# Causal attention and an fp4 feed-forward on one core: unrolled attention, two-bank exponentials, paired sums, numerators stored turned by DMA

### What is the reference?

```python
xn = layernorm(x)                                  # ln_g, ln_b
q, k, v = split(xn @ w_qkv.T + b_qkv)              # 8 x 16 x 1024 x 16
scores = where(causal, q @ k.T / sqrt(16), -inf)
probs = softmax(scores / 0.1) * clip(sigmoid(xn @ w_ent.T + b_ent), 0.1, 2.0)
x = layernorm(x + ((probs @ v) @ w_out.T + b_out) * 0.1)
h = silu(fp4_linear(x, w_gate)) * fp4_linear(x, w_up)      # 704 wide; fp4 in blocks of 16
return layernorm(x + fp4_linear(h, w_down))
```

### What was edited?

- The attention stage's hardware loop is gone: all 32 groups are written out.
- Scores go into two slots of two banks each. One exponential covers two banks: two heads of a 512- or 384-wide step, four heads of a narrower one (20 units a group instead of 48 exponentials).
- The numerators of two steps are computed together, six times a group.
- The pieces are packed into whole banks (38 a group); all of them use the masked reduction with the sign turned, so the negated maxima come out directly. GpSimd splits them into three bf16 parts ahead of the turn, TensorE turns all three in one bf16 matmul, and ScalarE copies the result.
- The turned numerators are no longer turned back: `oT` goes by DMA into `attn`, which now holds features on partitions, and the sums by DMA to memory. Once a batch the sums are loaded packed, VectorE inverts them, they are stored, loaded spread over the features, and GpSimd multiplies them in.
- The feed-forward stage drops its turn of `attn`; ScalarE copies it to `aT` in one instruction. The last batch is normalised there.
- The feed-forward weights are quantised in 7 parts instead of 28.

```diff
-WSTEPS = NG * (B - 1)
+WSTEPS = B - 1
...
+def units_of_group():
+    out = []
+    for s, (_, _, _, w) in enumerate(STEPS):
+        out += [(s, (0, 1)), (s, (2, 3))] if 2 * w > QUAD else [(s, (0, 1, 2, 3))]
+    return out
+SETS = [(s, s + 1) for s in range(0, NSTEP, 2)]
+EARLY = 10
+BESIDE = [2, 1, 2, 1, 3, 2, 1, 1, 2, 1, 2, 2, 2, 2, 2, 2, 2, 2, 3, 3]
+TURN_SLOT = 3
...
-        MX = [c.enter_context(nc.psum_tensor(f"mx{k}", [P, QUAD], F32)) for k in range(BANKS)]
-        ST = [c.enter_context(nc.psum_tensor(f"st{k}", [P, QUAD], F32)) for k in range(BANKS)]
+        MX = [c.enter_context(nc.psum_tensor(f"mx{k}", [P, QUAD], F32)) for k in range(BANKS)]
+        ST = c.enter_context(nc.psum_tensor("st", [P, SLOTS, 2, QUAD], F32))
...
+                def scatter(G, qc):                        # SyncE
+                    b, g = divmod(G, NG)
+                    row = 64 * (g % 2)
+                    sp.wait_ge(o_ready, 2 * G + qc + 1)
+                    for j in range(GH):
+                        sp.dma_start(turned_quad(attn[row + HD * j:row + HD * (j + 1)], quad(b, qc), g // 2),
+                                     oT[32 * j:32 * j + HD, qc]).then_inc(o_out[qc], 16)
+                    sp.dma_start(sums_d[G * GH:(G + 1) * GH, qc * QUAD:(qc + 1) * QUAD], oT[HD::32, qc]
+                                 ).then_inc(o_out[qc], 16)
...
+                for G in range(NGROUP):                    # SyncE
+                    b, k = divmod(G, NG)
+                    if G:
+                        scatter(G - 1, 1)
+                    for chunk in chunks(G)[:1]:
+                        load_inverse(i, *chunk)
+                    if 0 < G and G + 1 < NGROUP:
+                        load_values(G + 1)
+                    if G and G - 1 + NG < NGROUP:
+                        sp.wait_ge(pv_done, NSET * G)
+                        load_packed(sp, env, b + (k + NG - 1) // NG, (k + NG - 1) % NG)
+                    scatter(G, 0)
+                    if b and k == 0:
+                        load_sums(b - 1)
+                    if G + 1 < NGROUP:
+                        maxima(G + 1)
+                    if b and k == 0:
+                        store_inverse(b - 1)
...
-                def turn_sums(b, k, qc, last=False):       # TensorE
-                    pe.wait_ge(o_ready, groups(b, k, 2, qc + 2))
-                    pe.wait_ge(attn_ready, groups(b, k, 2, qc + 1))
-                    pe.wait_ge(mT_ready, groups(b, k, 1, qc + (0 if last else 1)))
-                    for t in range(TT):
-                        mm = pe.transpose(MISC[:, t * P:(t + 1) * P], oT[:, qc, t * P:(t + 1) * P], ident[:])
-                    mm.then_inc(oT_ps, 1)
+                def turn_maxima(G):
+                    pe.wait_ge(parts_ready, G + 1)
+                    if G + 1 < NGROUP:
+                        pe.wait_ge(piece_max, (G + 1) * NOPS + OPS_TO[TURN_AT - BANKS + 1])
+                    pe.matmul(MX[TURN_AT % BANKS][0:MROWS * GH * KT, 0:P], mparts[:].rearrange("p r c -> p (r c)"),
+                              identb[:], start=True, stop=True).then_inc(mT_ps, 1)
...
+                for G in range(NGROUP):                    # TensorE
+                    for u, (s, _) in enumerate(UNITS):
+                        to, es = beside(G, u)
+                        for e in es[:1]:
+                            piece(to, e)
+                        scores(G, u)                       # waits for exp_done of the unit two before
+                        for e in es[1:]:
+                            piece(to, e)
+                        if G + 1 < NGROUP and u == NUNIT - EARLY + TURN_SLOT - 1:
+                            turn_maxima(G + 1)
+                        if u + 1 == UNITS_TO[s] and s == SETS[SET_OF[s]][-1]:
+                            if SET_OF[s]:
+                                sums_of(G, SETS[SET_OF[s] - 1])
+                            elif G:
+                                sums_of(G - 1, SETS[-1])
...
+                    act.activation(pt[:, s % RING, heads[0]:heads[-1] + 1, 0:w], unit(u), ACT.Exp,
+                                   scale=EXP_SCALE).then_inc(exp_done, 1)
...
+                    ch.link(pool.tensor_copy(mparts[:, 0], src))                               # GpSimd
+                    ch.link(pool.tensor_tensor(mrest[:, 0], src, mparts[:, 0], ALU.subtract))
+                    ch.link(pool.tensor_copy(mparts[:, 1], mrest[:, 0]))
+                    ch.link(pool.tensor_tensor(mrest[:, 1], mrest[:, 0], mparts[:, 1], ALU.subtract))
+                    pool.tensor_copy(mparts[:, 2], mrest[:, 1]).then_inc(parts_ready, 1)
...
+                    pool.wait_ge(inv_in, 16 * (i + 1))
+                    pool.tensor_tensor(dst, dst, rs[:], ALU.mult).then_inc(normed, 1)
...
-                        red = dve.tensor_reduce(dst, src, X, ALU.max)
+                        mask = future[:, 2 * QUAD - w:] if k0 + w == P * (qt + 1) else future[:, 0:w]
+                        dve.tensor_tensor_reduce(out=masked[:, bank_of(e), at:at + w], in0=MX[bank_of(e)][:, at:at + w],
+                                                 in1=mask, scale=-1.0, scalar=-MASKED, op0=ALU.add, op1=ALU.min,
+                                                 accum_out=mneg[:, G % 2, k0 // QUAD, j, qt:qt + 1]
+                                                 ).then_inc(piece_max, 1)
...
-                        if t == TT - 1 and has(n, 3):      # TensorE, feed-forward
-                            turn_attn(n + 3)
...
+                    act.activation(aT[:], attn[:, bass.ds(TT * m, TT)].rearrange("p t h -> p (t h)"), ACT.Copy
+                                   ).then_inc(aT_ready, 1)
...
+                dve.wait_ge(sums_in, 16 * B)               # VectorE, feed-forward, ahead of its loop
+                dve.reciprocal(sums[:], sums[:]).then_inc(sums_inv, 1)
```

More of the change, by code:

```diff
@@ L24 @@
 NG = NH // GH
+NGROUP = B * NG
 KT = S // P
@@ L103, in build @@
     v_d = nc.dram_tensor("v_gated", [B, P, KT, H], F32, kind="Internal").ap()
+    sums_d = nc.dram_tensor("sums", [B * NH, S], F32, kind="Internal").ap()
+    inv_d = nc.dram_tensor("inverse_sums", [B * NH, S], F32, kind="Internal").ap()
     ctx = ExitStack()
@@ L114, in build @@
         identb = sb("identb", [P, P], BF16)
-        future = sb("future", [P, QUAD], BF16)
+        future = sb("future", [P, 2 * QUAD], BF16)
         attn = sb("attn", [P, TOK // P, H])
         wraw = sb("wraw", [P, WCOLS])
+        sums = sb("packed_sums", [P, P])
+        o_out = [sem(f"o_out{qc}") for qc in range(2)]
+        sums_in, sums_inv, inv_out = sem("sums_in"), sem("sums_inv"), sem("inv_out")
         env = dict(locals())
@@ L486, in attention @@
     wraw = env["wraw"]
[L487 to L493, removed]
+    qk_d, v_d, sums_d, inv_d = (env[k] for k in ("qk_d", "v_d", "sums_d", "inv_d"))
+    attn, identb, future, sums = (env[k] for k in ("attn", "identb", "future", "sums"))
+    SLOTS, VRING = 2, 2
     with ExitStack() as c:
@@ L550, in attention, with part, chunks @@
         W_DMAS = 5
-        W_SCALES, W_SIZE, W_ROUND = 3, 5, 6
-        def part(b, k):
-            return None if isinstance(b, int) else b * NG + (k - 1)
+        O_DMAS = GH + 1
+        W_GROUP, W_SCALES, W_SIZE, W_ROUND = 2, 0, 6, 8
+        INVERT_AT = 15
+        def part(G):
+            return G // NG if G % NG == W_GROUP and G // NG < WSTEPS else None
+        def chunks(G):
+            b, k = divmod(G, NG)
+            return [(b - 1, k - 1, qc) for qc in range(2)] if b and k in (1, 2) else []
         def blocks(v):
@@ L562, in spread, with beside, bank, unit @@
             return v.rearrange("p (n o) -> p n o", o=1).to_broadcast([P, WB, BLOCK])
[L564 to L594, removed]
+        def beside(G, u):
+            ahead, slot = divmod(u + EARLY, NUNIT)
+            to = G + ahead + 1
+            return (to, range(SLOT_AT[slot], SLOT_AT[slot + 1])) if to < NGROUP else (None, range(0))
+        def bank(u, j):
+            s, heads = UNITS[u]
+            w, i = STEPS[s][3], j - heads[0]
+            per = max(1, QUAD // w) if len(heads) == GH else 1
+            return ST[:, u % SLOTS, i // per, i % per * w:(i % per + 1) * w]
+        def unit(u):
+            s, heads = UNITS[u]
+            w = STEPS[s][3]
+            if len(heads) < GH:
+                return ST[:, u % SLOTS, :, 0:w]
+            return ST[:, u % SLOTS].rearrange("p a c -> p (a c)")[:, 0:GH * w].rearrange("p (j w) -> p j w", j=GH)
+        def quad(b, qc):
+            return slice(b * KT + TT * qc, b * KT + TT * qc + TT)
         with nc.Block() as block:
@@ L599, in _, with load_values @@
             def _(sp):
[L600 to L612, removed]
+                def load_values(G):
+                    if G:
+                        sp.wait_ge(v_spread, G)
+                    b, g = divmod(G, NG)
+                    sp.dma_start(vraw[:], v_d[b, :, :, g * GH * HD:(g + 1) * GH * HD]).then_inc(v_in, 16)
@@ L613, in maxima @@
```

(152 more changed lines are left out.)

364 lines of the change are left out of this document (152 added, 212 removed).

### What did one profiled run look like?

How to read it: one execution, slowest core, us unless ns; L and a number is a source line. 1 busy time by engine, 2 the same in 40 slices (tenths; PEclk the granted TensorE clock), 3 DMA queues, 4 the chain that set the end, 5 groups by cost and what they waited for, 6 DMA issues and landing times. The chain is left out here.

```text
span 1980.3 us, 39956 instructions
## 1 busy us (share of the span) xinstructions
PE 1860.0 (94%) x10820; PEld 989.0 (50%) x10820; DVE 1532.2 (77%) x4649; ACT 1046.5 (53%) x2217; POOL 553.5 (28%) x589
## 2 busy tenths in 40 slices
PE   7999869999999999999999999968999999999997
PEld 3555324343434344344343444345777777777765
DVE  5665658979878888788787888337888888888875
ACT  3555226767767666667676667733333433443331
POOL 4777600000000000000000000024555555455543
PEclk9999769999999999999999999979999999999998
DMA  5866663444535353525252541010010010001000
GB/s 162 237 207 192 153 112 55 62 58 59 72 46 73 45 72 44 77 40 76 41 76 45 72 59 21 2 40 22 1 43 21 21 37 26 21 21 42 11 11 32
DMA packets 126511, 124.23 MB, mean 63 GB/s; under 512 B 47840, under 2 KB 99168, under 8 KB 126304
## 3 DMA queue, kind: packets, MB, share of 16 engines
q1 hardware_dynamic: 126304, 121.75, 32.4%
HBM read 78.98 MB, written 41.94 MB: 61 GB/s over the span
## 5 line engine op out<-in xcount | busy, mean ns | idle before, releaser
L751 ACT ACTIVATE pt<-st 128x512 f32<-128x512 f32 (+3 forms) x1536 | 661.7, 494 | 384.1 <-PE st L676 297.8
L821 DVE CUSTOM_DVE_ANT_0 masked<-mx,future 128x384 bf16<-128x384 f32 (+3 forms) x1024 | 468.1, 486 | 110.1 <-PE mx L650 106.1
L673 PE MATMUL st<-qp,kp 99*128 99x512 bf16 (+3 forms) x1536 | 506.1, 335 | 31.8 <-issue 27.8
L650 PE MATMUL mx<-kp,qp 96*128 96x512 bf16 (+3 forms) x1536 | 517.8, 342 | 13.0 <-DVEq L925 6.8
L826 DVE TENSOR_REDUCE mxc<-mx 128x1 f32<-128x512 f32 x512 | 318.4, 682 | 62.4 <-PE mx L650 47.7
L691 PE MATMUL oo<-pt,vg 128*32 128x512 f32 (+3 forms) x3072 | 329.3, 501 | 0.2
L673 PEld LDWEIGHTS st<-qp,kp 99*128 99x128 bf16 x1536 | 150.7, 98 | 281.0 <-ACT pt L751 194.6
L650 PEld LDWEIGHTS mx<-kp,qp 96*128 96x128 bf16 x1536 | 152.3, 99 | 213.2 <-DVE mxc L821 71.2
L676 PE MATMUL st<-identb,future 128*128 128x128 bf16 x1024 | 223.0, 224 | 0.0
L800 POOL TENSOR_TENSOR wy<-wraw,winv 128x160 f32<-128x160 f32 x28 | 12.8, 457 | 695.0 <-DVE winv L892 695.0
L1191 PE MATMUL psum<-wdT,hT 128*128 128x256 f32 (+1 forms) x768 | 190.4, 390 | 0.0
(11 more groups left out here) (119 smaller groups left out, 2192.5 us busy)
## 6 DMA issues: line engine op xcount, KB each, us to landing
qk_parts<-parts SPq DMA_DIRECT2D x128, 192.0 KB, 2.9
qp<-qk_parts SPq DMA_DIRECT2D x192, 128.0 KB, 4.2
kp<-qk_parts SPq DMA_DIRECT2D x192, 128.0 KB, 6.8
attn<-in_x SPq DMA_DIRECT2D x16, 512.0 KB, 5.3
v_gated<-vp SPq DMA_DIRECT2D x16, 512.0 KB, 2.8
vraw<-v_gated SPq DMA_DIRECT2D x32, 256.0 KB, 8.3
xres<-in_x SPq DMA_DIRECT2D x16, 512.0 KB, 4.1
out<-x SPq DMA_DIRECT2D x16, 512.0 KB, 3.1
```

The costliest lines, as they stand in the source:

```text
L650: pe.matmul(MX[i % BANKS][:, 0:w], qp[g][0:ROWS, j, qt * P:(qt + 1) * P], kp[g][0:ROWS, j, k0:k0 + w], start=True, stop=True).then_inc(pie ...
L673: mm = pe.matmul(bank[:, 0:w], kp[g][0:ROWS + MROWS, j, kt * P:(kt + 1) * P], qp[g][0:ROWS + MROWS, j, q0:q0 + w], start=True, stop=not diag)
L751: act.activation(pt[:, s % RING, j, 0:w], ST[i % BANKS][:, 0:w], ACT.Exp, scale=EXP_SCALE).then_inc(exp_done, 1)
L821: red = dve.tensor_tensor_reduce(out=masked[:, i % BANKS, 0:w], in0=src, in1=future[:, QUAD - w:], scale=1.0, scalar=MASKED, op0=ALU.add, ...
```

### How fast was the old version?

| what | value |
|---|---|
| median of 3 runs | 1982.32 us (1978.45 to 1984.39) |
| profiled execution, its time / span | 1982.15 us / 1980.3 us |
| granted TensorE clock, mean over the span | 0.964 of full speed |
| busy over the span: TensorE, VectorE, ScalarE, GpSimd | 1860.0, 1532.2, 1046.5, 553.5 us |
| busy in 400 to 800 us (attention), same order | 390.15, 334.20, 266.58, 18.01 us |
| busy in 1240 to 1900 us (mostly feed-forward), same order | 625.79, 505.47, 275.24, 311.48 us |
| DMA in 400 to 800 us | 0.45 of the 16 engines' time, 61 GB/s |
| instructions executed | 39956 |

### Did it help?

The kernel now needs 1.5% less time.

The changed kernel takes 1951.9 us (median of 4 runs, 1948.34 to 1955.5); the kernel before took 1980.38 us on the same occasions. The ratio is 0.9854, 95% interval 0.9827 to 0.9882: 29 us faster, where 78 were forecast and the range ended at 1945 us.

A forecast was written before the change was run, and what follows sets the result against it. TensorE was taken to bound attention: 93 us saved over 32 groups, less about 0.8 us a group, left about 67 us; with feed-forward's 14 less 3 for sums, 1982 - 78 = 1904 us. Predicted 1902 us, range 1860 to 1945.

The forecast's parts named there:

- TensorE bounds the attention stage: Attention stage, 400 to 800 us: TensorE is busy 390 us, VectorE 334, ScalarE 267, so TensorE sets the pace.
- only work or gaps taken from TensorE itself shorten a group: Attention groups: 512-wide matmuls follow every 0.22 us nearly without a break; 2.9 of 30.1 us a group leave TensorE.
- becomes a closer second: Attention: VectorE needs some 23 us a group for maxima; part of about 0.8 us a group given back.
- Fewer switches into the numerators: Attention's numerator matmuls: six switches a group instead of twelve, saving TensorE 1.2 us a group.
- The turn of numerators off TensorE: Attention: dropping the turn of numerators, 0.49 us twice a group, saves TensorE 1.0 us a group.
- The back edge: Attention loop: 19.6 us in six breaks, at most 3.7 us each; removal saves about 0.7 us a group.
- sums' round trip: The sums' way through memory at the end costs about 3 us.
- Feed-forward, -14 us: Feed-forward stage: dropping the turn of attn, 0.87 us for each of 16 quads, saves 14 us.
- The way it could have ended on the other side: Attention: GpSimd's splits and added numerator transfers delay maxima 3 us or more a group; about 2000 us, slower 0.05.

### Why was the prediction wrong?

The forecast was 1902 us, from 1860 to 1945; 1951.9 us came out. The direction was right and the gain of 78 us was 29. The main cause of that outcome: pairing the numerators of two steps, forecast as a gain of 38 us, costs 61.6 us (1951.9 us with pairs, 1890.35 us one step at a time). That the kernel still got faster is due to a term that was forecast far too small: writing out the loop, taken as 22 us, alone gains 60 us (1920.63 against 1981.0 us). Taken in this order, everything else in the change is worth about -30 us: -60.4 + 61.6 - 30.3 = -29.1 us. That the direction came out right owes more to the loop than to the reasoning on the numerators. A plain group, below, is the stretch from one turn of the maxima to the next without the loop's edge, the inversion of sums or the quantising of weights.

- **"TensorE bounds the attention stage", and "only work or gaps taken from TensorE itself shorten a group".** Nearly true of the kernel before: its plain group shows TensorE busy 30.71 of 30.71 us, but this hides some 1.1 us in which pieces of scores start late, behind the reduction on VectorE that frees their bank. As a statement about the kernel after it failed: VectorE had 27 us of work in the same group, only 3.7 us less than TensorE, and the forecast took 2.2 us a group off TensorE while lengthening the blocks in which it gives VectorE nothing. That VectorE "becomes a closer second" was said, and priced at a share of 0.8 us a group.
- **Fewer switches into the numerators, -1.2 us a group.** This is the step that failed most. Its size as work of TensorE was fair: putting the six switches back by splitting each pair added 1.44 us a group. What it left out is that a pair holds TensorE 1.85 us instead of 1.00 us, in which VectorE runs dry (1.3 to 1.5 us behind a full-width pair), and TensorE pays for that later: in a plain group with pairs it stands about 1.0 us for VectorE's reductions and 0.4 us for an exponential on ScalarE, and one step at a time for neither. Two runs in which VectorE's reductions were cut by about 4 us a group (they leave half of some scores out of the maxima) show that VectorE's lack of slack decides: there pairs gain 0.5 us a plain group, 28.24 against 28.72 us, while with full reductions they cost 1.06 us, 29.78 against 28.72 us. Over 30 groups that is 32 of the 61.6 us. Most of the rest lies in the groups that invert sums or quantise weights: what the 30 stretches take beyond 30 plain ones is 39.6 us with pairs (933.0 less 30 x 29.78) and 14.5 us one step at a time (876.1 less 30 x 28.72), 25 us less.
- **The turn of numerators off TensorE, -1.0 us a group.** Not measured by itself. Together with two-bank exponentials and all else it is within the -30 us: one step at a time the plain group is 28.72 us, against 29.97 us with the loop written out and nothing else changed. These 1.25 us leave room for the 1.0 us but don't show it, as the packed pieces and the bf16 turn of the maxima are in them too.
- **The back edge, 0.7 us a group or some 22 us.** Mis-sized: 60 us. The wait itself, 3.66 us, was seen. Unseen was that TensorE's clock is granted at the lower level for most of the next 6.8 us, so an edge makes its stretch 6 us longer than the plain ones, 36 us for the six of them; and that every plain group becomes 0.9 us shorter without the loop: by the trace TensorE's pieces then hardly start late behind VectorE's reductions any more (1.1 us a plain group in the loop, 0.1 us written out). The Trainium skill says in its page "TensorE: Matmul & The Clock Gate", section "Loop structure matters more than you think", that the loop nest decides whether the array stays at full clock; the trace agrees, 1.00 in the plain group and 0.60 right behind the edge. The forecast also took 16 groups for 17 between two turns, and with that a mean of 30.1 us where it was 32.0 us; the mean then hid that three stretches in four were 31 us and the fourth 37 us. Reading every turn would have shown the edge at its full price.
- **"About 3 us for the sums' round trip ... at the end."** The round trip comes once a batch, and VectorE stands in its own queue up to 2.5 us for the sums to land. Moving the inversion four units later gained 15 us. That wait is mostly a consequence of the pairs too: one step at a time the groups with an inversion take no more than the others, all but one of seven.
- **Quantising the weights in 7 parts.** Not priced at all. Instructions four times as wide in VectorE's queue go with seven groups 2.35 us longer than the plain ones, 16 us (one step at a time 1.41 us longer); no run took the quantising out, so that it is the cause is likely and not shown.
- **Feed-forward, -14 us.** Nothing came of it. The turn held TensorE 0.87 us in each quad of 512 rows, but something beside TensorE's own row of matmuls takes as long: 39.07 us a quad before, 39.05 us after, and 39.05 us with eight idle transposes put back. The new waits of TensorE end with VectorE; that a ring through GpSimd and VectorE sets the time was argued and not shown.
- **The way it could have ended on the other side**, late maxima through GpSimd's splits, did not happen: the weight load of the turn waits for the last split 16.8 us in all, 29 times over 950 us, at most 0.6 us, where 3 us a group were feared.

What stays open: why VectorE is further behind inside the loop (no run took the loop's waits apart from its instructions), what TensorE does in the 3 us at the edge, and what sets the 39.05 us of a quad in the feed-forward stage.

### What carries over to other kernels?

Where a second engine has almost as much work as the first (27 us of 31 us here), an instruction order that saves switches on the first by longer blocks starves the second: compare the length of the block with the time for which the buffers left to the second engine keep it at work. Before a mean period is used, read every period: one in four that is 6 us longer is a different thing from 1.5 us on each. And an engine that shows as busy without a break may still be one of two equal bounds, so taking 0.87 us off it can buy 0.02 us; where the ends of its instructions are modelled, read the distances from start to start.

### What did the runs show of the hardware that was not expected?

- A hardware loop's back edge left TensorE idle for 3.0 to 3.7 us each time in this kernel, and behind it the granted clock was 0.60 over 6.8 us. The Trainium skill's page "Advanced Engine Details and Errata", section "Control Flow Timing", gives a compare and branch some 108 ns; the gap measured here at the edge is some thirty times that, so by this figure the branch alone isn't it.
- A wait of 3.11 us in which TensorE stood for VectorE was followed by a clock of 0.54 over 3.47 us, so that the pair behind it took 3.19 us instead of 1.85 us: a wait of 3 us cost over 4 us. With the inversion moved, the clock also fell (0.90 to 0.95 over a group) where no single wait of TensorE was longer than 0.8 us in that group; a wait of 1.00 us lay just ahead of it.
- Writing out 28 groups cost nothing that shows: TensorE was busy 848.29 of 850 us.
- Switching TensorE into 32-wide column blocks and back took about 0.24 us each time: 1.44 us came with six more of them a group, and two single 512-wide steps hold TensorE 2.00 us where a pair holds it 1.85 us, with some 0.1 us more ahead of each block. The Trainium skill's page "TensorEngine Tiling (Array Packing)", section "Key Properties", says that a change of the tiling mode drains TensorE; the trace agrees that the switch isn't free. With VectorE's reductions cut, the six switches that pairing saves shortened the plain group by only 0.5 us, as TensorE still waited 0.5 us.
